# A graph network kernel on one Trainium2 core: the first convolution's sums and the turned counts are made while the counts are built

**Profiler page.** The page is one execution under the profiler, slowest core; times in us unless marked ns, Lnnn a source line. Parts: engine busy times, 40 slices in busy tenths (PEclk is TensorE's granted clock), DMA queues, the critical chain, the costliest instruction groups (busy, mean ns, idle before and its releaser), DMA issues. The chain is left out here.

```text
span 4979.9 us, 90290 instructions
## 1 busy us (share of the span) xinstructions
PE 4183.8 (84%) x36043; PEld 2937.2 (59%) x36044; DVE 3162.6 (64%) x6084; ACT 1518.5 (30%) x4624; POOL 1857.0 (37%) x1803
## 2 busy tenths in 40 slices
PE   5666666666888899999997999998978998998998
PEld 5655655565666688633334333336966766666676
DVE  9999999996667632122435343443456776776776
ACT  5666666663655520000000000000012222222222
POOL 1000000000000000002777777674037777777775
PEclk8889899996999999999998999998989999999999
DMA  4555555544988887777886988877954444444444
GB/s 179 221 205 227 218 204 230 215 207 167 295 274 284 285 292 304 287 283 258 247 253 195 260 224 239 230 222 250 338 156 117 118 118 120 117 121 118 118 120 101
DMA packets 333697, 1047.66 MB, mean 210 GB/s; under 512 B 70047, under 2 KB 170681, under 8 KB 307929
## 3 DMA queue, kind: packets, MB, share of 16 engines
q1 hardware_dynamic: 273401, 977.80, 57.5%
q0 software_dynamic: 59872, 64.00, 6.3%
HBM read 719.70 MB, written 321.93 MB: 209 GB/s over the span
## 5 line engine op out<-in xcount | busy, mean ns | idle before, releaser
L1820 POOL DMA_INDIRECT e_rows<-parts_d,e_gidx x980 | 970.6, 990 | 542.2 <-issue 293.8
L2435 PE MATMUL acc<-stream,tab 128*65 128x512 f32 (+1 forms) x2548 | 1080.6, 579 | 1.4 <-DVE r L1955 1.4
L730 PE MATMUL acc<-hot_c,hot_s 128*128 128x196 bf16 x3136 | 664.3, 268 | 400.5 <-DVE hot_c L582 398.7
L1796 POOL DMA_INDIRECT recs_d<-recs,places_i x735 | 775.6, 1055 | 282.9 <-issue 222.0
L2435 PEld LDWEIGHTS acc<-stream,tab 128*65 128x65 f32 x2548 | 351.7, 141 | 638.9 <-issue 622.8
L732 PE MATMUL acc<-hot_c,hot_s 128*128 128x98 bf16 x3136 | 625.3, 222 | 0.0
L733 PE MATMUL acc<-hot_c,hot_s 128*128 128x98 bf16 x3136 | 621.3, 221 | 0.0
L730 PEld LDWEIGHTS acc<-hot_c,hot_s 128*128 128x128 bf16 x3136 | 331.5, 106 | 452.5 <-DVE hot_c L582 452.1
L582 DVE TENSOR_TENSOR hot_c<-hot_c,nums 128x784 bf16<-128x784 bf16 x1176 | 592.0, 556 | 0.0
L671 ACT CAST a_line<-acc 128x196 bf16<-128x196 f32 x1568 | 455.2, 359 | 364.6 <-PE acc L733 363.8
L1808 POOL DMA_INDIRECT d_fetch<-edges_in,d_row_of x28 | 54.0, 1928 | 1318.1 <-DVE d_row_of L2068 1123.0
(11 more groups left out here) (265 smaller groups left out, 6334.6 us busy)
## 6 DMA issues: line engine op xcount, KB each, us to landing
stream<-w_d SPq DMA_DIRECT2D x168, 1792.0 KB, 10.6
w_d<-w_line SPq DMA_DIRECT2D x49, 3136.0 KB, 14.1
stream<-a_d SPq DMA_DIRECT2D x98, 1568.0 KB, 7.7
a_d<-a_line SPq DMA_DIRECT2D x49, 1568.0 KB, 5.3
at_d<-stream SPq DMA_DIRECT2D x49, 1536.0 KB, 10.8
stream<-at_d SPq DMA_DIRECT2D x84, 896.0 KB, 6.9
e_lowT<-recs_d SPq DMA_DIRECT2D x126, 448.0 KB
e_lowT<-low_b_d SPq DMA_DIRECT2D x140, 224.0 KB
```

What stands on the lines that cost most here:

```text
L730: mm(to, s, cols[:, 0:2, :].rearrange("p a n -> p (a n)"), start=k % 2 == 0, stop=True, skip_group_check=True)
L1796: pool.indirect_dma_start(recs_d, bass.IndirectOffsetOnAxis(places_i[:, i % 2, t:t + 1], 0), recs[:, i * TPB + t, :], None, bounds_check=S ...
L1820: pool.indirect_dma_start(e_rows[:, i % GRING, t, :], None, parts_d, bass.IndirectOffsetOnAxis(e_gidx[:, i * EG + t:i * EG + t + 1], 0)).t ...
L2435: last = mm(to, table[:, s, :], wide_pieces[:, i % WIDE_SLOTS, 0:cols, d * P:(d + 1) * P], start=s == 0, stop=s == BLOCKS - 1)
```

**Old kernel.**

| | us |
|---|---|
| three executions, median | 4977.51 |
| the profiled execution, its own time | 4981.75 |
| its span, from the first to the last instruction | 4979.9 |
| PE busy | 4183.8 (84%) |
| DVE busy | 3162.6 (64%) |
| POOL busy | 1857.0 (37%) |
| ACT busy | 1518.5 (30%) |

**Reference program.**

```python
# layer 0: two convolutions over the same edges
agg = segment_sum(x[src], dst)
h   = relu(agg @ W1_rel + b1 + x @ W1_root)
out = relu(segment_sum(h[src], dst) @ W2_rel + b2 + h @ W2_root)
# layer 1: two weighted means over the edges (weights edge_weight)
# layer 2: dinv[row] * dinv[col] * x[col], summed by src (the transposed graph); needs each source's degree
# layer 3: a two-layer network for every edge, averaged by target
```

**Modification.** In the build, a line of counts is used while it is still in SBUF. PE turns and multiplies the nodes beside the first 16 groups, and DVE makes the first table there (`first_table`). For each block PE sums the products with the table and turns the tiles, one quad (`conv_quad`) behind each of groups 1 to 13 of the next block; ACT copies each turned quad behind the group's own copies; DVE takes the sums (`take_sums`) and finishes the nodes of each seven blocks in `r`. SP stores the turned line in two runs. To make room, `w_line` with two buffers becomes `w_half` with two halves of one line, and `w_d` gets a half axis; `hot_c` moves into the second table; the sets of PSUM banks go from three to two, and the check's bank numbers change. The dense path loses its first pass and starts with the table of the second convolution. Degrees are summed in the second pass: DVE reduces blocks 0 to 28 of each line, ACT sums blocks 29 to 48 by 20 activations with an accumulated output, and DVE adds both. The loads of weights read two half lines for each block.

```diff
-HOTS, PSETS, FETCHES = 3, 3, 3
+HOTS, PSETS, FETCHES = 3, 2, 3
+AT_RUNS = ((0, 7), (7, QUADS))
+ACT_FROM = 29
-        w_d = dram("w_d", [BLOCKS, P, LINE])
+        w_d = dram("w_d", [BLOCKS, 2, P, LINE // 2])
-            w_line = sb("w_line", [P, 2, LINE])
+            w_half = sb("w_half", [P, 2, LINE // 2])
+            at_runs = sb("at_runs", [P, 2, AT_RUNS[0][1] * QUAD * P], BF16)
...
# sync_build
+            for b in range(BLOCKS + 1):
+                if b >= 1:
+                    store_turned(b - 1, 0)
+                if b < BLOCKS:
+                    sp.wait_ge(group_laid, PER_BLOCK * b + PER_BLOCK // 2)
+                    sp.dma_start(w_d[b, 0], w_half[:, 0, :]).then_inc(half_stored[0], 16)
+                if b >= 1:
+                    store_turned(b - 1, 1)
+                if b < BLOCKS:
+                    sp.wait_ge(group_laid, PER_BLOCK * (b + 1))
+                    sp.dma_start(a_d[b], a_line[:, b % 2, :]).then_inc(line_stored[b % 2], 16)
+                    sp.dma_start(w_d[b, 1], w_half[:, 1, :]).then_inc(half_stored[1], 16)
...
# vector_build
+            def take_sums(b):
+                dve.wait_ge(block_summed, b + 1)
+                v.tensor_reduce(sums_d[:, b % (2 * PER_BANK), 0:D],
+                                bank(5)[:, 0:X3].rearrange("p (k f) -> p f k", k=3), AX.X, ALU.add)\
+                    .then_inc(block_taken, 1)
+                if b % PER_BANK == PER_BANK - 1:
...
+                    step(v.tensor_tensor(rv, sums_d[:, k % 2 * PER_BANK:(k % 2 + 1) * PER_BANK, 0:D], rv, ALU.add))
+                    step(v.tensor_scalar(rf, rf, 0.0, None, ALU.max))
+                for x_c in (2 * (o - 3), 2 * (o - 3) + 1):
+                    if 0 <= x_c < CHUNKS:
+                        first_table(x_c)
+                b, at = divmod(o, OCTS_B)
+                if at == 1 and b >= 2:
+                    take_sums(b - 2)
...
# scalar_build
+            def lay_turned(b, t):
+                run = int(t >= AT_RUNS[1][0])
+                first, m, cols = AT_RUNS[run][0], b * QUADS + t, quad_blocks(t) * P
+                if t == first and b >= 1:
+                    act.wait_ge(at_stored[run], 16 * (run + 1) * b)
+                act.wait_ge(at_turned, m + 1)
+                nc.scalar.copy(at_runs[:, run, (t - first) * QUAD * P:(t - first) * QUAD * P + cols],
+                               bank(6 + m % 2)[:, 0:cols]).then_inc(at_laid, 1)
...
+                if at == 0 and b >= 1:
+                    act.wait_ge(half_stored[half], 16 * b)
                 act.wait_ge(group_built, g + 1)
...
+                if g < CHUNKS:
+                    lay_x(g)
+                if b >= 1 and 1 <= i <= QUADS:
+                    lay_turned(b - 1, i - 1)
...
# tensor_build
+            def conv_quad(b, t):
+                line, m = a_line[:, b % 2, :], b * QUADS + t
+                if t == 0:
+                    pe.wait_ge(group_laid, PER_BLOCK * (b + 1))
+                    pe.wait_ge(x_ready, CHUNKS)
+                    if b >= 1:
+                        pe.wait_ge(block_taken, b)
+                blocks = range(t * QUAD, t * QUAD + quad_blocks(t))
+                for s in blocks:
+                    last = mm(bank(5)[:, 0:X3], line[:, s * P:(s + 1) * P], x3(0)[:, s, :],
+                              start=s == 0, stop=s == BLOCKS - 1)
+                if t == QUADS - 1:
+                    last.then_inc(block_summed, 1)
+                if m >= 2:
+                    pe.wait_ge(at_laid, m - 1)
+                for u, s in enumerate(blocks):
+                    last = mm(bank(6 + m % 2)[:, u * P:(u + 1) * P], line[:, s * P:(s + 1) * P], ident_b[:, :],
+                              start=True, stop=True)
+                last.then_inc(at_turned, 1)
...
+                if g < CHUNKS:
+                    turn_x(g)
+                if 0 <= g - 2 < CHUNKS:
+                    sum_x(g - 2)
+                if b >= 1 and 1 <= at <= QUADS:
+                    conv_quad(b - 1, at - 1)
...
# sync_dense
+                    sp.wait_ge(block_summed, BLOCKS + n - STREAMS + 1)
+                    sp.wait_ge(deg_read, n - STREAMS + 1)
+                sp.dma_start(counts_of(n % STREAMS), a_d[n]).then_inc(streamed[n % STREAMS], 16)
...
+                sp.dma_start(wide_pieces[:, slot, 0:n, :, :].rearrange("p t h n -> p (t h) n"),
+                             w_d[g * QUAD:g * QUAD + n, :, :, j * cols:(j + 1) * cols]
+                             .rearrange("b h p n -> p (b h) n")).then_inc(wide_in[slot], 16)
...
# scalar_dense
+            def sum_degrees(n):
+                act.wait_ge(streamed[n % STREAMS], 16 * (n // STREAMS + 1))
+                if n >= 2:
+                    act.wait_ge(deg_read, n - 1)
+                for s in range(ACT_FROM, BLOCKS):
+                    at = (s - ACT_FROM) * P
+                    ins = nc.scalar.activation(junk[:, n % 2, at:at + P], counts_of(n % STREAMS)[:, s * P:(s + 1) * P],
+                                               ACT.Copy, accum_out=deg_b[:, n % 2, s:s + 1])
+                ins.then_inc(deg_summed, 1)
...
# vector_dense
-                node(v.tensor_reduce(deg_b[:, :], counts_of(n % STREAMS).rearrange("p (b d) -> p b d", d=P),
+                node(v.tensor_reduce(deg_b[:, n % 2, 0:ACT_FROM],
+                                     counts_of(n % STREAMS)[:, 0:ACT_FROM * P].rearrange("p (b d) -> p b d", d=P),
                                      AX.X, ALU.add))
+                dve.wait_ge(deg_summed, n + 1)
+                node(v.tensor_tensor(deg[:, :], deg[:, :], deg_b[:, n % 2, :], ALU.add))
+                v.engine_nop().then_inc(deg_read, 1)
...
# vector_dense and tensor_dense_path
-            for c in range(CHUNKS):
-                table_chunk(0, c)
-            for p in (CONV1, CONV2):
+            for c in range(CHUNKS):
+                table_chunk(1, c)
```

More of the change, by code:

```diff
@@ L254, in build @@
[L254 to L264, removed]
@@ new lines, in build @@
+        low_turn = wide[:, 0:4 * P].rearrange("p (a e) -> p a e", e=P)
+        pairs = wide[:, 0:BLOCKS * 2 * D].rearrange("p (b f) -> p b f", b=BLOCKS)
+        blk, member, run, rank = (sorting[:, k, :] for k in range(4))
+        edge_acc = sorting[:, :, :].rearrange("p a k -> p (a k)")[:, 0:NBANK * BANK]
+        started = member[:, 0:TCH * (BLOCKS - 1)].rearrange("p (c b) -> p c b", c=TCH)
+        spent = slots[:, :, :].rearrange("p k w -> p (k w)")
+        y = spent[:, 0:BLOCKS * D]
+        h_wide = wide[:, SLOTS * G * P:SLOTS * G * P + BLOCKS * D]
@@ L666, in scalar_build @@
                     .rearrange("p a (w m k d) -> p a w m k d", w=2, m=2, d=W)
[L667 to L668 removed]
+                for m, (line, nodes, n) in enumerate(((a_line[:, b % 2, :], P, i), (w_half[:, half, :], P // 2, at))):
+                    to = line.rearrange("p (k n) -> p k n", n=nodes)[:, :, n * WG * W:(n + 1) * WG * W]\
                         .rearrange("p k (a w d) -> p a w k d", a=2, w=2)
@@ L679, in scalar_build @@
                     lay_buckets(S_BLOCKS.index(b - 1))
+            for t in range(QUADS):
+                lay_turned(BLOCKS - 1, t)
         def tensor_build(pe):
@@ new lines, in tensor_dense_path @@
+                    tensor_dense(pe, 1, c - 1)
+            pe.wait_ge(dense_out, CHUNKS * LAYER[CONV2])
+            for b in range(BLOCKS):
+                n, line = BLOCKS + b, counts_of(b % STREAMS)
+                pe.wait_ge(streamed[b % STREAMS], 16 * (b // STREAMS + 1))
+                pe.wait_ge(block_taken, n - 1)
+                for s in range(BLOCKS):
+                    last = mm(bank(6 + n % 2)[:, 0:X3], line[:, s * P:(s + 1) * P], x3(1)[:, s, :],
+                              start=s == 0, stop=s == BLOCKS - 1)
+                    if s == BLOCKS - 1:
+                        last.then_inc(block_summed, 1)
+                    if b % PER_BANK == 1 and b > 1 and s == 20:
+                        part_turn(CONV2, b // PER_BANK - 1)
+                    if b % PER_BANK == 1 and b > 1 and s == 34:
+                        part_q(CONV2, b // PER_BANK - 1)
+                    if b % PER_BANK == 2 and b > 2 and s == 20:
+                        part_dense(CONV2, b // PER_BANK - 1)
```

398 lines of the change are left out of this document (201 added, 197 removed).

**Forecast.** DVE was taken to bound the build, PE the second pass and the means. From 4981.75: -568.0 first pass, +75 build, +4 drain, +100 second pass, +10 weights, less 4.24, gives 4599 us, range 4497 to 4745.

**Outcome.** Faster: a run takes 8.7% less time than it did.

The changed kernel took 4550.96 us (median of four runs, 4535.52 to 4555.58) against 4979.09 for the kernel before on the same chip: a ratio of 0.9133, 95% interval 0.9109 to 0.9157. The forecast was 4599, 4497 to 4745. The profiled execution took 4548.02 us, with a span of 4546.2 and a mean granted clock of 0.942.

The account below looks back on a forecast made before the run.

Parts of the forecast that it names:

- What goes.: Dense path: first pass and its turning leave, 568.0 us; the dense step in front stays at 52.5 us.
- The build: DVE-bound stage grows by 75 us, range 53 to 176; new PE and ACT work lies beside DVE.
- the coupling: Build: waits added between engines, 22 us, bounds nothing and 123 (one oct lost in every block).
- The drain: After the build: last block's sums and turns, 6.62 us of copies, add 4 us, bounds 0 and 7.
- The second pass: Degree sums split between DVE and ACT make it 357 us against 256.5, 100 more.
- 140 X + 9.0: Second pass: ACT's us for seven lines, 140 sums plus old work and stalls; 51.0 at 0.30.
- X: Second pass: us per accumulating ACT activation of 128 numbers, taken as 0.30, between 0.22 and 0.53.
- The stall at the root: Second pass: ACT held by DVE's norms for 5.2 us, once in seven lines.
- The weights in half lines: Means: loads in 1792 B runs in place of 3584 cost 10 us, bounds 0 and about 60.
- Rivals 1 and 3: Second pass, ACT's sums: 1, X at 0.53, 4828, chance 0.10; 3, each accumulation drains ACT, 5040, chance 0.04.
- Rival 2: Build out of step: with two sets PE and ACT work in turn, 411 more, 4935; chance 0.06.
- Rival 4: Means: DMA becomes the bound, +60 in place of +10, 4649; counted with the forecast's 0.80.

Follow-up runs that it names:

- no_turn: Changed kernel without PE's turns of the counts in the build and ACT's copies of them, zeros stored instead: 4545.47 us, ratio 0.9098.
- burst: Changed kernel with all 13 quads of a block's sums and turns behind group 1 of the next block: 4719.86 us, ratio 0.9476.
- act24: Changed kernel with ACT summing 25 blocks of each line in the second pass and DVE 24: 4625.46 us, ratio 0.9279.
- act48: Changed kernel with DVE summing 48 blocks of each line in the second pass and ACT one: 4616.36 us, ratio 0.9257.
- root_late: Changed kernel with ACT's root of a part's norms behind the next line's degree sums: 4555.72 us, ratio 0.9134.
- short_runs: Changed kernel with weight loads in the means split into runs of 768 and 1024 B: 4558.16 us, ratio 0.914.
- after: The changed kernel itself, against the kernel before: 4550.96 us, ratio 0.9133.
- woven: Changed kernel with ACT's root, turned copies and products at a part's end set among the next lines' degree sums: 4518.19 us, ratio 0.9073.
- woven_fold33: As woven, with 33 blocks on DVE, 16 on ACT, and DVE adding halves in bf16 twice before reducing: 4512.99 us, ratio 0.905.
- woven_fold33_q: As woven_fold33, with ACT's two products 12 sums earlier: 4467.28 us, ratio 0.8948.

**Why the prediction was right.**

**What goes.** The 568.0 us of the first pass went with its work, which proves little; that the dense step would stay as long was a forecast, and it held (-1.5).

**The build** was +55.3 where I had 53 + 22. The mechanism held: DVE is busy 98% of it, PE 86 and ACT 87. DVE's added work was 1183.61 - 1137.86 = 45.7 busy for my 53. The step that was mis-sized is the coupling: I took 22 us, and DVE's idle time grew by 9.6 (1155.7 - 1137.86 = 17.8 to 1211 - 1183.61 = 27.4). The larger part of that are DVE's waits for PE, 6.1 us, of which no_turn loses 5.9. That three octs are enough cover was the reason I gave for a low value, and burst shows the other end: with the cover passed, the same work costs 163 more. That is a third more than my upper bound for the coupling (one oct for each block, 123): one oct is no bound for work that comes in one piece. A slip that changed no sum: a group is 12 matmuls on PE, four windows of three, not 16.

**The drain** was +4.4 for 4, and that is at least partly luck: I had it from 6.62 us of copies, and no_turn, without them, shortened it by 1.0. What makes up the rest of the 4.4 stays open.

**The second pass.** The mechanism and the size of a part were right: 140 X + 9.0 with the measured 0.292 gives 49.9, and seven lines took 50.7. That X came out at 0.292 for my 0.30 is partly luck, since the row that I took it from is another engine's, and ACT's two instructions last 0.31 and 0.20 us where DVE's last 0.35 and 0.08. The 0.53 from two undivided operations was too high. The estimate from the Trainium skill (ScalarE: Activation LUTs, What ACT_TABLE_LOAD costs), 0.20, was too low; its formula is for an activation without the read-out. What was wrong is the count: I charged the 9.0 us of old work and stalls in all seven parts. The first part has no norms before it, and ACT's sums began at 1281.5, before the dense step had ended; it took 339.8 - 6 x 50.7 = 35.6 us. That is 15 of the 17 us between +100 and +83.3. act24 (0.32 us for each further sum) and act48 confirm the two sides of the balance that I set up between ACT and DVE. The stall at the root was of the length that I read off (5.2 forecast, 5.4 measured), but root_late shows that it is one part of a chain: it can be moved, not removed, until every step of the chain stands among other work.

**The weights in half lines** were -2.2 us for my +10; short_runs shows that even 13% more per byte stays hidden.

**The rivals.** Rivals 1 and 3 fell with X = 0.292. Rival 2, two sets of banks out of step, fell with DVE's idle time, which grew by 9.6 us in all, so that two sets in place of three can't have cost more; three sets with the new work were not run. (Its sum is 408 more, not 411.) burst lets DVE wait for PE by another way, the work in one piece. Rival 4 fell with a DMA share of 0.82 (0.80 before) and the same length of the means. Between the profiled executions the sum missed by 54.7 us (4602.75 to 4548.02): 19.7 in the build, 16.7 in the pass, 12.2 in the means, 6.5 in stages that I had counted as unchanged, and 0.4 the other way in the drain. Nearly all the misses lie on one side, so the forecast was not held up by errors that cancel. The high end of the range was added up with +123 for the build, which is the bound of the coupling alone; with the 176 that the text gives it is 4797.5, not 4744.5. The result doesn't come near the high end.

**What to carry to other kernels.**

A stage whose engines wait on each other can vanish into a stage that another engine bounds, if its work comes in pieces smaller than the bounding engine's run-ahead; the pieces matter as much as the totals (here 9.6 us of idle time on DVE in pieces, 163 us more in one burst). When a sum is divided between engines, look next at the serial chain that passes through the same queues: moving one of its steps moves the stall, and here the balance of work decided only with all steps placed at the time their input was ready. Before dividing a reduction between engines, make it cheaper: two bf16 additions of halves and a short reduction took 3.3 us for 33 blocks where a plain reduction took 4.0 for 29.

**What the runs showed of the hardware.**

The dense step of the second table, from PE's first instruction to the second pass, took 50.95 or 50.96 us in the profiles of after and of nine experiments, at a granted clock of 0.50. In woven it took 32.0 us. From 1245 to 1255 us, first after, then woven:

```profile
1245.00:1255.00 10.00, 10.00 (x42) 8.56 (x42) 5.50 (x15) 1.52 (x3) 0.00 (x0) 0.50 1.01 430
```

```profile
1245.00:1255.00 10.00, 10.00 (x77) 8.54 (x77) 9.31 (x27) 2.58 (x5) 0.00 (x0) 1.00 1.00 426
```

Ahead of it PE had next to nothing to do in either, during the drain's check (0.67 us of work from 1225 to 1230, none from 1230 to 1235), and the clock stood at 0.50 when the step began. In woven it was 1.00 (2.4 GHz) from 1245 to 1255 us and 0.98 from there to the pass; in after it stayed at 0.50 (1.2 GHz) until the pass. Two more runs were made for this.

**woven_again** is woven, unchanged.

> The kernel woven once more, unchanged, for its profile alone: its dense step of the second table took 32.0 us at a granted clock of 1.00, where ten other profiles have 50.95 at 0.50. If something in this program raises the clock, the step is 32 us again; if it is of the single execution, it is most likely 51.

It took 4536.93 us in its one run, and the step 50.96 (1239.60 to 1290.56):

```profile
1245.00:1255.00 10.00, 10.00 (x42) 8.51 (x41) 5.63 (x15) 1.63 (x3) 0.00 (x0) 0.50 0.98 405
```

So the program alone does not decide it. Nor does the chip alone that it ran on: woven's also ran burst, short_runs and woven_fold33, which had 50.95. woven's four runs lie within 6 us, which steps of both lengths among them would hardly allow, but only one of the four has a profile. **warm** gives PE work on constants in the check:

```diff
+            def warm(n):
+                for s in range(n):
+                    mm(bank(0)[:, 0:P], ident_b[:, :], ident_b[:, :], start=True, stop=True)
+            warm(70)
             pe.wait_ge(wrongs_summed, 1)
             mm(bank(4)[:, 0:2 * WCH], ones[:, :], ...
+            warm(32)
```

> As woven_fold33_q, with matmuls of constants on PE while DVE does the check at the end of the build: 70 ahead of PE's part in the check, 32 behind it, about 6 us in all, in a time in which PE had nothing to do. If PE's idle time there is what leaves the clock low, the dense step runs at 1.00 and takes some 32 us in place of 50.95: the time falls by 15 to 19 from 4467, to about 4450. Rival: the step starts at 0.50 all the same, since PE is idle for 5 us more before its first instruction, and the time stays within 8 of 4467.

Measured 4464.88 us (4452.9 to 4476.01), ratio 0.8971 (0.8943 to 0.8999), no change that can be told from woven_fold33_q. Its profiled execution took 4452.9 and had the step in 31.7 us (1236.24 to 1267.97):

```profile
1245.00:1255.00 10.00, 10.00 (x76) 8.37 (x75) 9.28 (x27) 2.92 (x6) 0.00 (x0) 1.00 1.01 433
```

The other three took 4458.57 to 4476.01, and without profiles it can't be said at which clock. The median fits the rival and the profiled step the theory, so the run settles nothing. What decides between 32 and 51 us stays open; the 19 us are more than several of the edits, so a difference of that size between two kernels is not to be put down to an edit before the step has been looked up in both profiles.

PE's clock moved in the second pass too. Its 2677 matmuls there are the same in all runs. They kept PE busy 264.16 us at a mean granted clock of 0.93 in after, 265.57 at 0.91 in woven_fold33 and 245.27 at 0.98 in woven_fold33_q; in woven it was 275.51 at 0.88:

```profile
1270.40:1593.00 322.60, 275.51 (x2677) 254.96 (x2677) 265.96 (x250) 296.79 (x1957) 0.00 (x0) 0.88 0.62 226
```

So a change of order there is worth what the waits say only together with what the clock does.
